# Merging the first output projection with the routing stage of a transformer tower

### What is the reference?

```python
# attention 0, its end: o is the heads' output, (tokens, 256)
y = o @ Wo + bo
h = h + (y - mean(y)) * rsqrt(var(y) + EPS) * gamma + beta
# mixture of experts: E = 8 experts, 2 of them for each token
x_flat = _layernorm(h).reshape(N, 256)
logits = x_flat @ gate_w.T + gate_b
probs = softmax(logits)
topk_vals, topk_idx = top_k(probs, 2)
out = sum over the two experts e of topk_vals * (relu(x_flat @ w1[e] + b1[e]) @ w2[e] + b2[e])
```

### What was edited?

The first use of `rows_out_stage` and `route_stage` become one stage, `out_and_route_stage`. The second norm's statistics of a sequence follow right behind its residual on VectorE; GpSimd turns them into a scale and an offset; ScalarE, no longer VectorE, writes the normed rows; TensorE transposes them and computes logits between and after the projections. The transposes have one pair of banks each where they had two, and the projection leaves in pairs of tiles that share a bank. The first two gathers move from the end of the routing stage to the start of the expert stage, behind its barrier. `rows_out_stage` keeps only the path without a norm.

```diff
 def out_and_route_stage(...):
+        x_t, z_t = (quarter(n).rearrange("p (s c n) -> p s c n", s=2, c=DC) for n in range(2))
+        y = quarter(2).rearrange("p (s j n) -> p s j n", s=2, j=TPS)
-        ps_x = [[st.ps(f"x{s}{c}", [P, SEQ]) for c in range(DC)] for s in range(2)]
+        ps_x = [st.ps(f"x{c}", [P, SEQ]) for c in range(DC)]
+        ps_z = [st.ps(f"z{c}", [P, SEQ]) for c in range(DC)]
+        ps_y = [st.ps(f"y{pair}", [P, 2, D]) for pair in range(TPS // 2)]
...
 # GpSimd
+                def second_norm(b):
+                    inverse_deviation(mv2, mv2_ready, var_eps2, rstd2, pool_step, b)
+                    pool.tensor_tensor(low[:, seq], mv2[:, seq, 0], minus_one[:, 0:1].to_broadcast([P, TPS]), ALU.mult
+                                       ).then_inc(pool_step, 1)
+                    pool.wait_ge(pool_step, count(steps))
+                    pool.tensor_tensor(offset[:, seq], low[:, seq], rstd2[:, seq], ALU.mult).then_inc(norm2_ready, 1)
+                for b in range(SEQS):
+                    inverse_deviation(mv, mv_ready, var_eps, rstd, rstd_ready, b)
+                    if b:
+                        second_norm(b - 1)
...
+                second_norm(SEQS - 1)
-                pool.wait_ge(rows_stored, count(16 * SEQS))
-                pool.wait_ge(gather_known, count(1))
-                for t in range(2):
-                    feed.gather(pool, t)
 # TensorE
+                turn(0)
+                turn(1)
+                project(0)
+                turn(2)
+                project(1)
+                turn(3)
+                turn_gate()
+                project(2)
+                turn_normed(0)
+                project(3)
+                for b in range(SEQS):
+                    logits(b)
+                    if b + 1 < SEQS:
+                        turn_normed(b + 1)
 # ScalarE
+                def normed_rows(b):
+                    act.wait_ge(norm2_ready, count(b + 1))
+                    for t in range(TPS * b, TPS * b + TPS):
+                        nc.scalar.activation(xn[:, t, :], resid[:, t, :], ACT.Identity, scale=rstd2[:, t:t + 1],
+                                             bias=offset[:, t:t + 1]).then_inc(row_ready, 1)
+                for b in range(SEQS):
+                    rows_turned(b)
...
+                for b in range(SEQS):
+                    normed_rows(b)
+                    normed_turned(b)
 # VectorE
+                def add_normed(b):
...
+                    dve.wait_ge(added, count(TPS * b + TPS))
+                    statistics(stats2, mv2, stats2_ready, mv2_ready, lambda j: resid[:, TPS * b + j, :], b)
+                for b in range(SEQS):
+                    leave_psum(b)
+                    if b:
+                        add_normed(b - 1)
+                add_normed(SEQS - 1)
-                for b in range(SEQS + 1):
-                    if b < SEQS:
-                        norm.statistics(nc, dve, lambda t: resid[:, t, :], b)
-                    if b:
-                        dve.wait_ge(norm.rstd_ready, count(b))
-                        norm.rows(nc, dve, resid, lambda j: xn[:, TPS * (b - 1) + j, :], b - 1, row_ready)
 # experts_stage, GpSimd
             def _(pool):
+                for t in range(2):
+                    feed.gather(pool, t)
                 pool.wait_ge(x_ps, count(1))
 # tower
-            rows_out_stage(nc, "attn0_out", ident, output, resid, prefetch=loads)
-            route_stage(nc, "route", ident, resid, rows, L0_ffn_gate_w, L0_ffn_gate_b, gates, tile_expert, gather_row,
-                        scatter_row, x_rows, feed, v_rows1)
+            out_and_route_stage(nc, "route", ident, output, resid, rows, loads, L0_ffn_gate_w, L0_ffn_gate_b, gates,
+                                tile_expert, gather_row, scatter_row, x_rows, feed, v_rows1)
```

More of the change, by code:

```diff
@@ L1217, in _ @@
                     output.heads_over_sums(SEQS - 1, i).then_inc(row_ready, 1)
[L1218 to L1231, removed]
             @block.tensor
@@ L1273, in _ @@
             def _(dve):
[L1274 to L1316, removed]
+                for t in range(TILES):
+                    dve.wait_ge(y_ps, count(t + 1))
+                    nc.vector.tensor_tensor(resid[:, t, :], ps_y[t % TPS][:], resid[:, t, :], ALU.add
+                                            ).then_inc(y_left, 1)
@@ L1368, in route_stage @@
     E = EXPERTS
+    rows_all, wf, vector = output.rows, output.wf, output.vector
     with st:
-        norm = Norm(st)
-        x_t = spare[:, 0:TPS].rearrange("p t h d -> p (t h d)").rearrange("p (s c n) -> p s c n", s=2, c=DC)
+        quarter = lambda n: spare[:, TPS * n:TPS * n + TPS].rearrange("p t h d -> p (t h d)")
+        x_t, z_t = (quarter(n).rearrange("p (s c n) -> p s c n", s=2, c=DC) for n in range(2))
+        y = quarter(2).rearrange("p (s j n) -> p s j n", s=2, j=TPS)
+        at_rest = quarter(3).bitcast(FP16).rearrange("p (k t r) -> p k t r", k=2, t=TILES)
+        stats, stats2 = (st.sb(x, [P, TILES, 6], F32) for x in ("stats", "stats2"))
+        mv, mv2 = (st.sb(x, [P, TILES, 2], F32) for x in ("mv", "mv2"))
+        var_eps, var_eps2, rstd, rstd2, low, offset = (
+            st.sb(x, [P, TILES], F32) for x in ("var_eps", "var_eps2", "rstd", "rstd2", "low", "offset"))
+        minus_half, eps, minus_one = (st.sb(x, [P, 1], F32) for x in ("minus_half", "eps", "minus_one"))
+        settle = st.sb("settle", [P, 1], F32)
         gw = st.sb("gw", [E, D], F32)
@@ L1421, in _ @@
                 sp.dma_start(gb[:], row_on_all_partitions(gate_b, E)).then_inc(loaded, 16)
+                for on_chip, dram, arrived in prefetch:
+                    sp.dma_start(on_chip, dram).then_inc(arrived, 16)
                 for b in range(SEQS):
@@ L1432, in _ @@
             def _(pool):
[L1433 to L1446, removed]
@@ L1447, in _ @@
-                pool.wait_ge(rows_stored, count(16 * SEQS))
-                pool.wait_ge(gather_known, count(1))
-                for t in range(2):
-                    feed.gather(pool, t)
+                for i in range(TPS):
+                    output.heads_over_sums(SEQS - 1, i).then_inc(head_ready, 1)
+                pool.memset(minus_half[:], -0.5).then_inc(const, 1)
+                pool.memset(minus_one[:], -1.0).then_inc(const, 1)
+                pool.memset(eps[:], LN_EPS).then_inc(const, 1)
@@ new lines, in _, with inverse_deviation @@
+                pool.wait_ge(const, count(3))
+                steps = 0
+                def inverse_deviation(mv, mv_ready, var_eps, rstd, ready, b):
+                    nonlocal steps
+                    seq = slice(TPS * b, TPS * b + TPS)
+                    pool.wait_ge(mv_ready, count(TPS * b + TPS))
+                    pool.tensor_tensor(var_eps[:, seq], mv[:, seq, 1], eps[:, 0:1].to_broadcast([P, TPS]), ALU.add
+                                       ).then_inc(pool_step, 1)
+                    steps += 1
+                    pool.wait_ge(pool_step, count(steps))
+                    pool.tensor_tensor(rstd[:, seq], var_eps[:, seq], minus_half[:, 0:1].to_broadcast([P, TPS]), ALU.pow
+                                       ).then_inc(ready, 1)
@@ L1452, in _ @@
+                second_norm(SEQS - 1)
             @block.tensor
             def _(pe):
-                pe.wait_ge(loaded, count(32))
-                for c in range(DC):
-                    last = nc.tensor.transpose(ps_w[:, c, :], gw[:, c * P:(c + 1) * P], ident[0:E, 0:E])
-                last.then_inc(gw_ps, 1)
-                pe.wait_ge(gw_ready, count(1))
-                def turn(b):
-                    if b >= 2:
-                        pe.wait_ge(x_ready, count(DC * (b - 1)))
+                def turn(b):
+                    if b:
+                        pe.wait_ge(x_ready, count(DC * b))
+                    for j in range(TPS):
+                        if b == SEQS - 1:
+                            pe.wait_ge(head_ready, count(j + 1))
+                        for c in range(DC):
+                            last = nc.tensor.transpose(ps_x[c][:, j * P:(j + 1) * P],
+                                                       rows_all[:, TPS * b + j, c * P:(c + 1) * P], ident[:])
+                    last.then_inc(turned, 1)
@@ new lines, in project @@
+                def project(b):
+                    pe.wait_ge(x_ready, count(DC * b + DC))
+                    for j in range(TPS):
+                        if b and j % 2 == 0:
+                            pe.wait_ge(y_left, count(TPS * (b - 1) + j + 2))
+                        for c in range(DC):
+                            last = nc.tensor.matmul(ps_y[j // 2][:, j % 2], x_t[:, b % 2, c, j * P:(j + 1) * P],
+                                                    wf[:, c, :], start=c == 0, stop=c == DC - 1)
+                        if j % 2:
+                            last.then_inc(y_ps, 1)
@@ L1463, in turn, with turn_gate, turn_normed @@
+                def turn_gate():
```

(74 more changed lines are left out.)

79 lines of the change are left out of this document (48 added, 31 removed).

### What does the profiler show before the change?

How to read it: one execution, slowest core, us unless ns; L and a number is a source line. 1 busy time by engine, 2 the same in 40 slices (tenths; PEclk the granted TensorE clock), 3 DMA queues, 4 the chain that set the end, 5 groups by cost and what they waited for, 6 DMA issues and landing times. The chain is left out here.

```text
span 1317.6 us, 24159 instructions
## 1 busy us (share of the span) xinstructions
PE 1015.6 (77%) x8166; PEld 741.8 (56%) x8167; DVE 685.9 (52%) x1929; ACT 601.1 (46%) x1114; POOL 218.8 (17%) x321
## 2 busy tenths in 40 slices
PE   0004738888836299999999456799999998699998
PEld 0003713333436299999999446577777776354554
DVE  2448557777284511111111195888988895723432
ACT  2444316666501033323232234799999995312221
POOL 5002005433320122222222020300000000200000
PEclk9999959999975599999999779899999999799999
DMA  8981965310171265555545329704040002000000
GB/s 343 426 332 46 295 185 141 78 50 2 7 283 64 81 216 181 179 187 173 191 169 190 144 86 297 205 2 97 2 97 2 2 2 58 1 0 16 16 17 16
DMA packets 79853, 160.73 MB, mean 122 GB/s; under 512 B 18956, under 2 KB 59476, under 8 KB 76436
## 3 DMA queue, kind: packets, MB, share of 16 engines
q1 hardware_dynamic: 75252, 147.27, 34.3%
q0 software_dynamic: 4512, 12.33, 2.8%
HBM read 124.90 MB, written 34.47 MB: 121 GB/s over the span
## 5 line engine op out<-in xcount | busy, mean ns | idle before, releaser
L1754 ACT ACTIVATE experts_h_t<-experts_ps_h,b1c 128x128 f32<-128x128 f32 x312 | 89.2, 368 | 227.3 <-PE experts_ps_h L1706 227.3
L1083 ACT ACTIVATE attn_core_prob<-attn_core_neg,attn_core_row_min 128x512 f32<-128x512 f32 x256 | 176.6, 721 | 24.8 <-DVE attn_core_row_min L1127 22.4
L1127 DVE CUSTOM_DVE_ANT_0 attn_core_neg<-attn_core_ps_s,neg_rel 128x512 f32<-128x512 f32 x256 | 168.6, 685 | 31.9 <-PE attn_core_ps_s L1027 31.9
L1036 PE MATMUL attn_core_ps_t<-ident,attn_core_prob 128*128 128x128 f32 x1024 | 162.1, 281 | 12.2 <-ACT attn_core_prob L1083 12.1
L1036 PEld LDWEIGHTS attn_core_ps_t<-ident,attn_core_prob 128*128 128x128 f32 x1024 | 117.7, 142 | 58.5 <-ACT attn_core_prob L1083 45.0
L1706 PEld LDWEIGHTS experts_ps_h<-experts_x_t,feed_w_of 128*128 128x128 f32 x1248 | 146.4, 193 | 2.5 <-issue 0.6
L1706 PE MATMUL experts_ps_h<-experts_x_t,feed_w_of 128*128 128x128 f32 x1248 | 146.7, 276 | 0.3 <-DVE experts_x_t L1774 0.3
L1717 PE MATMUL experts_ps_y<-w_all,experts_h_t 128*128 x624 | 141.0, 379 | 0.0
L921 DVE CUSTOM_DVE_ANT_0 attn_core_junk<-attn_core_ps_s,neg_causal 128x384 bf16<-128x384 f32 (+3 forms) x256 | 113.5, 486 | 42.2 <-PE attn_core_ps_s L796 41.1
L1717 PEld LDWEIGHTS experts_ps_y<-w_all,experts_h_t 128*128 128x128 f32 x624 | 115.6, 190 | 14.2
L877 ACT ACTIVATE attn_core_prob_t<-attn_core_ps_t 128x1024 f32<-128x1024 f32 (+1 forms) x96 | 83.9, 878 | 67.5 <-PE attn_core_ps_t L820 66.3
(11 more groups left out here) (237 smaller groups left out, 1586.5 us busy)
## 6 DMA issues: line engine op xcount, KB each, us to landing
feed_w_of<-in_L_ffn_w SPq DMA_DIRECT2D x39, 1024.0 KB, 4.8
embed_ring<-in_L_tok_weight SPq DMA_DIRECT2D x16, 2000.0 KB, 14.9
qk_scratch<-attn_qk_parts SPq DMA_DIRECT2D x32, 384.0 KB, 4.4
attn_q<-qk_scratch SPq DMA_DIRECT2D x6, 1536.0 KB, 9.4
attn_k<-qk_scratch SPq DMA_DIRECT2D x6, 1536.0 KB, 16.1
qk_scratch<-attn_qk_parts SPq DMA_DIRECT2D x32, 256.0 KB, 4.4
w_all<-in_L_ffn_w SPq DMA_DIRECT2D x8, 1024.0 KB, 10.7
qk_scratch<-attn_qk_parts SPq DMA_DIRECT2D x32, 128.0 KB, 5.0
```

The source lines that it names most:

```text
L1036: last = nc.tensor.transpose(ps_t[slot][:, kt * P:(kt + 1) * P], prob[:, slot, kt * P:(kt + 1) * P], ident[:])
L1083: nc.scalar.activation(prob[:, slot, 0:width[i]], neg[:, slot, 0:width[i]], ACT.Exp, bias=row_min[:, slot:slot + 1], scale=-1.0).then_inc( ...
L1127: nc.vector.tensor_tensor_reduce(neg[:, slot, 0:width[i]], ps_s[n % 2][:, 0:width[i]], neg_bias[:, lo:lo + width[i]], 1.0, BIG, ALU.add, A ...
L1754: last = nc.scalar.activation(h_t[:, s, m, :], ps_h[s][m // PER_BANK][:, m % PER_BANK, :], ACT.Relu, bias=b1c[:, bass.ds(e * HC + m, 1)])
```

### How long did it take before?

| what | us |
|---|---|
| median of three runs | 1320.83 |
| the profiled execution, its own time | 1319.33 |
| its span in the trace | 1317.6 |
| `attn_out` stage: first instruction | 355.2 |
| `attn_out`: first bias addition on VectorE | 359.63 |
| `attn_out` and `route`: four statistics passes / four aggregations | 1.40 / 0.36 |
| `attn_out`: the two scaling passes of a sequence, each | 1.64 and 1.67 |
| GpSimd: the sum / the power -0.5 of one sequence | 0.35 / 1.12 |
| `attn_out`: one sequence projected at the full clock | 3.62 |
| `route`: last normed row written by VectorE | 402.47 |
| `route`: logits of one sequence on TensorE | 3.42 |
| `route`: row numbers known, first gather issued on GpSimd | 445.88 |
| `route`: second gather, start and duration | 447.30, 0.95 |
| gathers: from issue to landing, least and most | 2.7 and 6.4 |
| granted TensorE clock, 355 to 370 / 370 to 388 / 388 to 452 | 0.89 / 0.79 / 0.50 |

### Did it help?

New time over old: 0.9964, so close to no change.

The changed kernel takes 1318.18 us (median of its runs, 1316.07 at best) beside 1323.28 us for the kernel before in the same runs; the ratio is 0.9964 with a 95% interval of 0.995 to 0.9977. So it is faster by 0.36%, some 4.8 us, where 1311 us (about 10 us less) had been forecast: the direction was right, the size was half, and the time lies outside the range. One of the changed kernel's seven executions, in the slow state, took 2174.30 us; it is left out of the ratio, and no trace shows its cause.

A forecast was written before the change was run, and what follows sets the result against it. VectorE was taken to bound the projection stage, then half-clock TensorE behind a barrier. Logits 7.5 us sooner and 2.5 us from later gathers made 10 us, so 1311 us, range 1306 to 1316.5.

The forecast's parts named there:

- VectorE bounds the first stage, and a sequence costs it 2.0 us more: Projection stage: statistics pass (1.40), aggregations (0.36) and waits add some 2.0 us, so 8.3 us a sequence; four make 8.0.
- The single pair of transpose banks delays the first bias addition by 1.3 us: Start of the projection stage: the single transpose buffer makes VectorE's first bias addition about 1.3 us later.
- The fourth projection behind the first normed transposes costs 1 us of clock: Late projection stage: the fourth projection waits on TensorE until near 378; the clock falls in that gap, charged at 1 us.
- A tail of 10.8 us from VectorE's last aggregation to the logits: Last sequence: GpSimd 2.3, normed rows 1.5, transposes 1.95, copies 1.08, logits 3.42, hand-overs 0.5; logits ready near 409.
- The gathers issued behind the barrier gain 2.5 us: Hand-over to the expert stage: barrier 2.6, issue 1.1, landing 3, near 7 us instead of 9.3, gaining 2.5 us.
- The way to a slower kernel: Half-clock fourth projection holds VectorE up by 4, VectorE's sequences add 7, gathers cost 3: 1324 us; slower chance 0.03.
- the sum's start: VectorE's old projection-stage end at 387.87, onto which the added work was laid, giving its last aggregation near 398.3.
- The rival: Raised with the experiments, without a chance: TensorE's clock, at 1.2 GHz behind idle gaps, gives the overlap's gain back.
- the ScalarE term: In the serial tail of the last sequence: ScalarE's normed rows take 1.5 us.

### Why the time fell by half of what was forecast

Main cause: the merge takes 13.9 us off the stretch behind the last residual (28.75 to 14.81 us, from the end of the last residual to the first use of the logits), and VectorE, which sets the pace ahead of it, reaches its last residual 13.5 us later than before. In the changed kernel's trace only 0.4 us remain up to the logits, and 1.9 us in another trace of the same code up to there; the later gathers add 1.8. The median fell by 0.36%, about 4.8 us (0.9964, interval 0.995 to 0.9977).

Point by point, with the step of the forecast first:

- VectorE bounds the first stage, and a sequence costs it 2.0 us more. Right for a sequence without waits: 8.24 us from one bias addition to the next (379.64 to 387.88, where the aggregation ahead of the last bias additions ends), where 6.32 passed and 8.3 had been forecast. The forecast laid on four times 2.0 us. With the fourth projection moved ahead in TensorE's order, so that VectorE does not wait for it, VectorE needs 33.03 us from its first bias addition to its last residual instead of 28.24, and 1.85 us more for the last statistics, 6.6 us in all: in the first sequences part of the new work falls where VectorE had waited before.
- Nothing was put down for the new stage's start. That term was missing: the stage raises 33 semaphores ahead of its barrier where the old one raised 11, and the gap between the attention stage and the first transposes grew from 1.83 to 3.55 us. The kernel before with 22 unused semaphores added has the same gap, 3.56 us, and takes 0.19% more (1.0019, interval 1.0009 to 1.0028).
- The single pair of transpose banks delays the first bias addition by 1.3 us. The banks do delay it, and by about that much, but the first bias addition came 8.61 instead of 4.43 us behind the first transposes, 4.2 us later. The second transposes wait for ScalarE's copies of the first, so the projection begins 4.88 instead of 2.24 us behind; it then runs at 1.2 GHz for longer (5.35 us), and its first hand-over is a pair of tiles, not one. In two other traces with the same code up to there its clock rose earlier (4.45 and 4.40 us) and the first bias addition came 7.7 us behind, so 0.9 of the 4.2 us comes and goes with the clock. With sequence 1 transposed into idle banks, and the fourth projection moved, it came 6.57 us behind, 1.15 us sooner than with the projection moved alone, and the logits 1.14 us sooner. The kernel before with 22 more semaphores starts its projection just as late, 3.44 us behind the first transposes, and has its first bias addition at 4.61 us; so 2.0 us of the delay lie between the start of the projection and its first hand-over. How they divide between handing over pairs and the clock was not tried.
- The fourth projection behind the first normed transposes costs 1 us of clock. It cost 2.6 us of waits on VectorE (1.31 twice), as the projection began at 385.46 and took 5.76 us; in the run with the gathers put back to the end of the routing stage it took 4.12 us, and the wait was 0.9 us. Putting it ahead of those transposes took the kernel to 1315.51 us, 2.7 us below the changed one. In that place no wait was left even where it ran mostly at 1.2 GHz (6.28 us, in the run that also transposed sequence 1 into idle banks). Filling the idle gap ahead of it with useless transposes brought it to 3.62 us and removed the wait in the late place too. It is luck that the first point's overestimate (8.0 for 6.6 us) and this underestimate (1 for 2.6 us) nearly cancel.
- A tail of 10.8 us from VectorE's last aggregation to the logits. It was 12.96 us (403.86 to 416.82), for the forecast was a sum of durations that left two queues out. The four normed rows took 2.07 us on ScalarE and not 1.5; ScalarE was still copying the third sequence's transposes and began 0.8 us late; and TensorE computed the third sequence's logits until 410.07, 1.5 us beyond the rows' end at 408.53. All of it ran at 1.2 GHz, as forecast.
- The gathers issued behind the barrier gain 2.5 us. Right in direction and mechanism: 8.36 instead of 10.13 us from the row numbers to the expert stage, 1.8 us. The forecast's 9.3 us for the old hand-over began at the first gather's issue at 445.88 us; VectorE had written the row numbers at 445.07. Put back, the gathers made it 10.61, and the time 1.3 us more.
- The way to a slower kernel (half clock for the fourth projection, VectorE at 10 us a sequence, gathers that cost 3 us) did not come: only the first of the three happened, in most of that projection.

The step that failed is the sum's start. It laid the new VectorE work onto the old end of the stage, as if the stage's head stayed within 1.3 us of where it was, when it moved by 5.9 us (1.7 and 4.2). Of the 7 us by which the logits missed the forecast, 4.6 lie there, 2.2 in the tail and 0.5 in VectorE's work and its waits for the fourth projection. With TensorE's order and the banks of one sequence mended and the rest of the change as it was, the kernel took 1313.08 us (0.9931, interval 0.9915 to 0.9948): 9.1 us by the ratio, 7.3 us by the trace up to the expert stage, though the start of that stage was still 3.9 us longer than before.

The rival, that TensorE's low clock gives the gain back, is in part open. It is not what sets the wait for the fourth projection, which order alone removes. In the tail TensorE was at 1.2 GHz before the change as well, so the clock did not make it worse there; keeping TensorE busy in two gaps gave 1317.29 us, no gain that is shown, as its second half got in the way of work. In the head 0.9 us of the loss went with it, and what the tail would be at 2.4 GHz was not reached.

For the ScalarE term, the Trainium skill, page "ScalarE: Activation LUTs", section "What ACT_TABLE_LOAD costs", puts an ACTIVATE at 186 ns plus 0.833 ns an element, adds about 93 ns for each per-partition scale or bias, and lets neighbours overlap by about 93 ns. For 256 elements and both operands that makes an estimate of 0.585 us for one and 2.06 us for four. The trace agrees: 586 ns in the median, 2.06 to 2.08 us for four. The forecast's 1.5 us is what four plain copies of the same size would take, at the 377 ns of such a copy in the trace of before.

### What carries over to other kernels?

When stages are merged, cost the head first: what must happen before the bounding engine's first instruction (semaphores raised, a single pair of banks for two transposes in a row, the size of the first hand-over) moves what follows. Here 1.15 us taken off the head came out as 1.14 us at the logits, as long as no new wait took its place: with sequence 0 merely projected first, 1.6 us taken off the head were lost again. In an engine's program, work that the bounding engine waits for goes ahead of work that has slack: one swapped pair of calls was worth 2.7 us by the medians. A tail is not the sum of its own durations; look for what its engines are still doing for the sequence before.

### What did the runs show of the hardware?

- Raising a semaphore from GpSimd ahead of a barrier took 78 ns each: 22 more made the gap 1.73 us longer (1.83 to 3.56). The second attention's output stage, which the change left with 5 instead of 11, has a gap of 1.16 instead of 1.63 us, again 78 ns each.
- A barrier behind two gathers still under way came late: with the gathers issued early, TensorE was released by the barrier 10.1 to 11.1 us after the row numbers, with them issued behind the barrier it had its tile after 8.2 to 8.4 us. That the barrier waits for the gathers' landing fits these numbers and was not isolated.
- GpSimd's addition of 128x4 took 0.20 us beside VectorE's bias additions or an idle VectorE, and 0.35 us beside its scalar_tensor_tensor, which reads two operands from SBUF; GpSimd's power took 1.01 and 1.12 us. The Trainium skill, page "GPSIMD Engine Reference", section "1. Specifications", says that its SBUF interfaces are shared with VectorE, with contention from instructions with two SBUF inputs, and the trace agrees.
- TensorE's granted clock was 0.50 (1.2 GHz) in every stretch from 398 to 417 us of the changed kernel, although it was busy for 5.83 of the 7 us from 405 to 412. In the kernel before it was 0.50 as well from 398 to 412, with TensorE busy for all of these 14 us. Work that had come back did not raise the clock before the logits were done.
- The same stage ran at different clocks in different executions. The second attention's output stage began with sixteen transposes that took 1.94 us in four traces and 3.65 us in two, and from there to VectorE's last addition 18.5 us passed in the four and 20.9 us in the two (19.4 us in the two traces in between). The difference is half of the gain that was measured here, so a difference of 2 us between two single traces has to be placed before it is explained.
